# Layer 1 self-attention in a decoder kernel: half-head projections laid out by DMA, masked minimum on VectorE, probabilities scaled ahead of the turn, values stationary

## The diff under test

- The columns of the query and key weights are put in another order on the host: one projection gives the first halves of four heads, the next the second halves. The rotary products are then four whole 128x512 multiplications on VectorE for each kind and four heads (two for each projection), GpSimd subtracts and adds them, and eight DMAs on SyncE's queue bring 32 partitions each to where the heads lie in `D_qk`. ScalarE's swaps are gone.
- The causal mask is a constant in SBUF. VectorE's `tensor_tensor_reduce` adds mask and scores, scales by -1/8, writes the result to SBUF and keeps its minimum; ScalarE exponentiates in SBUF. TensorE's mask multiplication is gone, and so is the small multiplication that made the bias.
- The probabilities are scaled by GpSimd (128x768) before they are turned. In `attend` the values are the stationary side, so the output comes out turned already; ScalarE copies it to `D_aT`, and `back` is gone. `accumulate` goes into the loop of units where projections have ended.
- Scores run three units ahead of the turn instead of one, projections nine instead of five.
- The loop over the first two pairs is written out on every engine.

```diff
-    c["sin"][np.arange(128) % DH >= DH // 2] *= -1
...
+        mask = sb("mask", [128, KEYS])
...
-        D_t = even([128, 2, 2, TOK])
-        D_sw = sb("D_sw", [128, 2, TOK])
-        D_qk = even([128, 2, 2, TOK])
-        D_mx, D_nb = sb("D_mx", [128, 2, 2, 2]), sb("D_nb", [128, 2, 2, 2])
-        D_sum, D_rs = sb("D_sum", [128, 2, 2, 2]), sb("D_rs", [128, 2, 2, 2])
-        D_p = even([128, 2, 2, KEYS])
+        D_mx = sb("D_mx", [128, D_SLOTS, 2, 2])
+        D_sum, D_rs = sb("D_sum", [128, D_SLOTS, 2, 2]), sb("D_rs", [128, D_SLOTS, 2, 3])
+        D_p = even([128, D_SLOTS, 2, KEYS])
         D_pT = even([128, 2, 2, KEYS])
-        D_ao = even([128, HP, TILES, 128])
-        D_aT = even([128, 2, TOK])
+        D_qk = even([128, 2, 2, 2, TOK])
+        odd.restart(A_V_WORDS)
+        D_t = [even([128, 4, TOK]), even([128, 4, TOK]), odd([128, 4, TOK])]
+        D_aT = odd([128, AT_SLOTS, TOK])
...
         UNITS = ROWS * HP
-        AHEAD = 5
-        FREE = UNITS - 4
+        AHEAD = 3
+        EARLY = 9
+        WO_FROM = 2 * HP - EARLY
...
+        def rotated(p, m):
+            group, kind = divmod(m, 2)
+            return D_qk_in[group % 2][kind](p, 16 * 8 * (group // 2 + 1))
...
-            def project(hp, kind):
-                n = 2 * hp + kind
+            def project(n):
                 if n >= 4:
                     pe.wait_ge(*D_t_ok(p, n - 1 if n >= 6 else n - 3))
-                pe.matmul(ps[:, proj_bank(n), :], D_w[:, kind, 128 * hp:128 * hp + 128], D_xT[:], start=True, stop=True)\
-                  .then_inc(D_pr_ps.sem, 1)
+                pe.matmul(ps[:, proj_bank(n), :], D_w[:, n // 2 % 2, 128 * (n // 4 * 2 + n % 2):][:, 0:128], D_xT[:],
+                          start=True, stop=True).then_inc(D_pr_ps.sem, 1)
             def scores(u):
                 hp, r = heads_of(u)
-                banks = [2 + 2 * (u % 2) + hh for hh in range(2)]
-                pe.wait_ge(*D_exp(p, max(u - 1, 0)))
-                for bank in banks:
-                    diagonal = ps[:, bank, :].rearrange("p (a b k) -> p a b k", a=2, b=2)[:, :, 0, :]
-                    pe.matmul(diagonal, identb[:], causalb[:].unsqueeze(1).to_broadcast([128, 2, 128]),
-                              start=True, stop=True)
-                pe.wait_ge(*D_qk_ok(p, 2 * hp + 2))
+                if u >= 2:
+                    pe.wait_ge(*D_mx_ok(p, u - 1))
+                if u % 4 == 0:
+                    for kind in range(2):
+                        pe.wait_ge(*rotated(p, hp // 2 * 2 + kind))
                 for queries, keys, first in ((slice(0, 128), slice(0, 128), 0), (slice(128, SEQ), slice(0, SEQ), 128)):
                     for hh in range(2):
                         part = slice(64 * hh, 64 * hh + 64)
-                        q = D_qk[part, hp % 2, 0, SEQ * r:SEQ * r + SEQ]
-                        k = D_qk[part, hp % 2, 1, SEQ * r:SEQ * r + SEQ]
-                        mm = pe.matmul(ps[:, banks[hh], first:first + keys.stop], q[:, queries], k[:, keys],
-                                       start=False, stop=True, skip_group_check=True)
+                        q, k = (D_qk[part, hp // 2 % 2, hp % 2, kind, SEQ * r:SEQ * r + SEQ] for kind in range(2))
+                        mm = pe.matmul(ps[:, score_bank(u) + hh, first:first + keys.stop], q[:, queries], k[:, keys],
+                                       start=True, stop=True)
                 mm.then_inc(D_s_ps.sem, 1)
             def turn(u):
-                pe.wait_ge(*D_exp(p, u + 1))
+                pe.wait_ge(*D_p_ok(p, u + 1))
                 pe.wait_ge(*D_o_sb(p, u))
                 for hh in range(2):
                     for b in range(3):
-                        mm = pe.transpose(ps[:, 6 + hh, 128 * b:128 * b + 128], D_p[:, u % 2, hh, 128 * b:128 * b + 128],
-                                          ident[:])
+                        mm = pe.transpose(ps[:, 6 + hh, 128 * b:128 * b + 128],
+                                          D_p[:, u % D_SLOTS, hh, 128 * b:128 * b + 128], ident[:])
                 mm.then_inc(D_pT_ps.sem, 1)
             def attend(u):
                 hp, r = heads_of(u)
                 pe.wait_ge(*D_pT_sb(p, u + 1))
-                for hh in range(2):
-                    v = [D_v[:, 2 * r + t, 128 * hp + 64 * hh:128 * hp + 64 * hh + 64] for t in range(2)]
-                    pT = [D_pT[:, u % 2, hh, 128 * b:128 * b + 128] for b in range(3)]
-                    o = ps[:, 6 + hh, KEYS:512]
-                    pe.matmul(o[:, 0:64], pT[0], v[0], start=True, stop=True)
-                    pe.matmul(o[:, 64:128], pT[1], v[0], start=True, stop=False)
-                    mm = pe.matmul(o[:, 64:128], pT[2], v[1], start=False, stop=True)
+                for block, keys, t in ((0, 0, 0), (1, 0, 1), (2, 1, 1)):
+                    for hh in range(2):
+                        mm = pe.matmul(ps[64 * hh:64 * hh + 64, 6 + t, KEYS:512],
+                                       D_v[:, 2 * r + keys, 128 * hp + 64 * hh:128 * hp + 64 * hh + 64],
+                                       D_pT[:, u % 2, hh, 128 * block:128 * block + 128],
+                                       start=keys == 0, stop=keys == t)
                 mm.then_inc(D_o_ps.sem, 1)
+            def accumulate(hp):
+                pe.wait_ge(*D_t_ok(p, 2 * HP))
+                pe.wait_ge(*D_o_sb(p, 2 * hp + 2))
+                for t in range(TILES):
+                    mm = pe.matmul(ps[:, 1, 128 * t:128 * t + 128], D_aT[:, hp % AT_SLOTS, 128 * t:128 * t + 128],
+                                   D_wo[:, hp, :], start=hp == 0 and t == 0, stop=hp == HP - 1 and t == TILES - 1)
+                mm.then_inc(D_wo_ps.sem, 1)
+            for n in range(4):
+                project(n)
             for n in range(2 * TILES):
-                if n % 2 == 0:
-                    project(*divmod(n // 2, 2))
                 if n >= 2:
                     pe.wait_ge(*D_v_sb(p, n - 1))
                 t, half = divmod(n, 2)
                 pe.matmul(ps[:, 6 + half, :], D_xT[:, 128 * t:128 * t + 128], D_wv[:, 512 * half:512 * half + 512],
                           start=True, stop=True).then_inc(D_v_ps.sem, 1)
-            def back(hp):
-                pe.wait_ge(*D_t_ok(p, 2 * HP))
-                pe.wait_ge(*D_o_sb(p, 2 * hp + 2))
-                pe.wait_ge(*D_aT_sb(p, max(hp - 1, 0) if hp > UNITS - FREE else hp))
-                if back_bank(hp) == 2:
-                    pe.wait_ge(*D_exp(p, UNITS))
-                for t in range(TILES):
-                    mm = pe.transpose(ps[:, back_bank(hp), 128 * t:128 * t + 128], D_ao[:, hp, t, :], ident[:])
-                mm.then_inc(D_aT_ps.sem, 1)
-            def accumulate(hp):
-                pe.wait_ge(*D_aT_sb(p, hp + 1))
-                for t in range(TILES):
-                    mm = pe.matmul(ps[:, 1, 128 * t:128 * t + 128], D_aT[:, hp % 2, 128 * t:128 * t + 128], D_wo[:, hp, :],
-                                   start=hp == 0 and t == 0, stop=hp == HP - 1 and t == TILES - 1)
-                mm.then_inc(D_wo_ps.sem, 1)
-            for n in range(TILES, AHEAD):
-                project(*divmod(n, 2))
+            pe.wait_ge(*D_v_sb(p, 2 * TILES))
+            project(4)
+            project(5)
             pe.wait_ge(*D_t_ok(p, 4))
-            pe.wait_ge(*D_v_sb(p, 2 * TILES))
             scores(0)
+            scores(1)
+            project(6)
+            project(7)
+            scores(2)
+            project(8)
             for u in range(UNITS):
-                if u + 1 < UNITS:
-                    scores(u + 1)
-                early = u - FREE
-                if early >= 1:
-                    accumulate(early - 1)
                 turn(u)
-                if u + AHEAD < 2 * HP:
-                    project(*divmod(u + AHEAD, 2))
-                if early >= 0:
-                    back(early)
+                if u + AHEAD < UNITS:
+                    scores(u + AHEAD)
                 attend(u)
-            for hp in range(UNITS - FREE, HP):
-                back(hp)
-                accumulate(hp - 1)
+                if u + EARLY < 2 * HP:
+                    project(u + EARLY)
+                elif u - WO_FROM < HP - 1:
+                    accumulate(u - WO_FROM)
             accumulate(HP - 1)
...
-            def swap_halves(hp, kind):
-                n = 2 * hp + kind
-                act.wait_ge(*D_pr_ps(p, n + 1))
-                act.wait_ge(*D_qk_ok(p, max(n - 1, 0)))
-                for src, dst in ((slice(96, 128), slice(64, 96)), (slice(64, 96), slice(96, 128))):
-                    ins = act.activation(D_sw[dst, kind, :], ps[src, proj_bank(n), :], ACT.Copy, scale=-1.0)
-                ins.then_inc(D_sw_ok.sem, 1)
...
-            def exps(u):
-                act.wait_ge(*D_nb_ok(p, u + 1))
-                act.wait_ge(*D_pT_ps(p, max(u - 1, 0)))
-                act.wait_ge(*D_o_sb(p, max(u - 1, 0)))
-                for hh in range(2):
```

(224 more changed lines are left out.)

3 lines of the change are left out of this document (removed).

## The program it belongs to

```python
def _L1_attn_ref(x, gamma, beta, Wq, Wkv, Wo):
    ...
    xn = (x - mu) / jnp.sqrt(var + 1e-05) * gamma + beta
    q = xn @ Wq                                   # 128 -> 1024
    k, v = jnp.split(xn @ Wkv, 2, axis=-1)
    q, k, v = map(to_heads, (q, k, v))            # [8, 16, 256, 64]
    q = apply_rope(pos, q) * SCALE                # t * cos + rotate_half(t) * sin
    k = apply_rope(pos, k)
    sim = jnp.einsum('bhid,bhjd->bhij', q, k)
    sim = jnp.where(causal_mask, neg, sim)
    attn = jax.nn.softmax(sim, axis=-1)
    out = jnp.einsum('bhij,bhjd->bhid', attn, v)
    return out.transpose(0, 2, 1, 3).reshape(b, n, INNER) @ Wo
...
x = _layernorm(x + _L1_attn_ref(x, ...), axis=-1)
```

## The kernel as it stood

| | |
|---|---|
| median of 3 runs | 1126.17 us |
| profiled execution, its own time | 1125.15 us |
| its span in the profile | 1123.1 us |
| mean granted TensorE clock | 0.866 |
| PE busy | 899.9 us (80%) |
| DVE busy | 609.9 us (54%) |
| ACT busy | 468.3 us (42%) |
| POOL busy | 253.5 us (23%) |
| stage D of the fourth pair: first projection under way at, first turn starts at, output addition starts at | 977.57 / 992.78 / 1076.42 us |
| busy from 1000 to 1060 us: PE, DVE, ACT, POOL | 52.88, 52.43, 44.13, 26.60 us |
| granted clock from 1000 to 1060 us | 1.00 |

### One profiled run, no edit

How to read it: one execution, slowest core, us unless ns; L and a number is a source line. 1 busy time by engine, 2 the same in 40 slices (tenths; PEclk the granted TensorE clock), 3 DMA queues, 4 the chain that set the end, 5 groups by cost and what they waited for, 6 DMA issues and landing times.

```text
span 1123.1 us, 15713 instructions
## 1 busy us (share of the span) xinstructions
PE 899.9 (80%) x5600; PEld 683.2 (61%) x5600; DVE 609.9 (54%) x1453; ACT 468.3 (42%) x1133; POOL 253.5 (23%) x203
## 2 busy tenths in 40 slices
PE   5985997789868998879876998879875758788864
PEld 4874885646655775736665876736563536555653
DVE  3456454369745473358836573359923233379624
ACT  2322222268633431357734431367743202377622
POOL 3002002155320001154511001144400002255201
PEclk9777986899987996989998996989997757899977
DMA  8100000000000000000000000000000000000000
GB/s 300 60 1 10 1 1 10 10 1 1 2 1 1 13 1 10 10 1 1 1 1 1 10 1 10 1 1 1 1 1 0 10 0 1 1 1 2 1 1 9
DMA packets 11134, 13.71 MB, mean 12 GB/s; under 512 B 1318, under 2 KB 9900, under 8 KB 10668
## 3 DMA queue, kind: packets, MB, share of 16 engines
q1 hardware_dynamic: 11052, 12.66, 3.3%
HBM read 11.61 MB, written 1.05 MB: 11 GB/s over the span
## 4 chain that ended last, share of the span: by engine, by line
PE 30%; DVE 13%; issue 12%; ACT 3%; POOL 3%; POOLq 0%; DVEq 0%; ACTq 0%
DVE even L1195 3%; PE ps L1038 3%; PE ps L1088 2%; DVE even L1197 2%; PE ps L1065 2%; DVE D_mx L1204 2%; PE ps L886 1%; POOL rstd L1493 1%; PE ps L1105 1%; PE ps L879 1%; PE ps L1055 1%; PE ps L898 1%; PE ps L1076 1%; PE ps L496 1%; PE ps L862 1%
## 5 line engine op out<-in xcount | busy, mean ns | idle before, releaser
L1157 ACT ACTIVATE even<-ps,D_nb 128x128 f32<-128x128 f32 (+1 forms) x256 | 103.9, 421 | 22.6 <-DVE D_nb L1206 22.6
L1493 POOL TENSOR_TENSOR rstd<-rstd,minus_half 128x4 f32<-128x4 f32 (+1 forms) x24 | 26.8, 1115 | 361.7 <-DVE rstd L1652 361.7
L1246 POOL TENSOR_TENSOR even<-even 128x512 f32<-128x512 f32 x64 | 81.1, 1267 | 103.0 <-issue 94.1
L1195 DVE TENSOR_TENSOR even<-ps,sin_sb 32x512 f32<-32x512 f32 x128 | 87.1, 681 | 28.9 <-ACT D_sw L1141 26.6
L1239 POOL TENSOR_TENSOR even<-D_sw,sin_sb 64x512 f32<-64x512 f32 x64 | 81.0, 1265 | 58.8 <-ACT D_sw L1141 53.1
L1165 ACT ACTIVATE even<-ps 128x768 f32<-128x768 f32 x64 | 51.8, 810 | 75.0 <-PE ps L1065 75.0
L1141 ACT ACTIVATE D_sw<-ps 32x512 f32<-32x512 f32 x128 | 75.3, 589 | 14.8 <-PE ps L1038 13.0
L1065 PE MATMUL ps<-pack_A_sb,even 128*128 128x128 f32 x384 | 55.7, 282 | 29.4 <-ACT even L1157 14.9
L1038 PE MATMUL ps<-even,D_w_sb 128*128 128x512 f32 x128 | 73.2, 657 | 3.5 <-ACT even L1133 3.5
L496 PE MATMUL ps<-odd 96*128 96x33 f32 x512 | 68.4, 291 | 7.5 <-DVE x L571 6.7
L453 PEld LDWEIGHTS ps<-A_kT,even 128*128 128x128 f32 x512 | 71.5, 219 | 3.6 <-issue 3.6
(11 more groups left out here) (257 smaller groups left out, 1922.3 us busy)
## 6 DMA issues: line engine op xcount, KB each, us to landing
C_wi_sb<-in_C_wi SPq DMA_DIRECT2D x1, 2048.0 KB, 7.8
C_wo_sb<-in_C_wo SPq DMA_DIRECT2D x1, 2048.0 KB, 12.3
x<-in_x SPq DMA_DIRECT2D x5, 256.0 KB, 2.8
ctx<-in_ctx SPq DMA_DIRECT2D x4, 256.0 KB, 2.8
D_w_sb<-in_D_w SPq DMA_DIRECT2D x1, 1024.0 KB, 14.3
out<-ysum SPq DMA_DIRECT2D x4, 256.0 KB, 2.3
even<-in_F_w SPq DMA_DIRECT2D x2, 256.0 KB, 3.1
D_wv_sb<-in_D_wv SPq DMA_DIRECT2D x1, 512.0 KB, 15.1
```

The source lines that it names most:

```text
L1157: ins = act.activation(D_p[:, u % 2, hh, keys], ps[:, 2 + 2 * (u % 2) + hh, keys], ACT.Exp, bias=D_nb[:, u % 2, t, hh:hh + 1], scale=DH ** ...
L1195: dve.tensor_tensor(rows(D_t[dst, kind, 1, :]), rows(ps[src, bank, :]), sin[src, :].unsqueeze(1).to_broadcast([32, ROWS, SEQ]), ALU.mult)
L1246: pool.tensor_tensor(D_qk[:, hp % 2, kind, :], D_t[:, kind, 0, :], D_t[:, kind, 1, :], ALU.add)\
```

## Timing with the edit

New time over old: 0.9621, so faster.

The changed kernel took 1079.79 us (median of 4, 1074.1 to 1083.61) against 1123.07 us (median of 4) for the kernel before: a ratio of 0.9621, 95% interval 0.9579 to 0.9663, 43 us less. (The 1126.17 us that the forecast starts from was the median of the first three of these four.) The profiled execution has a span of 1081.6 us, against 1123.1 before. Two of the thirteen executions of the kernel before that were timed beside the first four experiments were slow ones; the comparisons there use the eleven fast ones, whose median is 1118.19 us.

A forecast was written before the change was run, and what follows sets the result against it. TensorE was to pace stage D's units at 4.1 us. Per pair, 12 us from units and 4 from the end, less 9 at the start, net 7; 28 in four, from 1126.17 to 1098 us, range 1068 to 1138.

The forecast's parts named there:

- VectorE waits for GpSimd in every unit, and the change takes that away: Stage D before: VectorE's bias multiplication takes 1.26 us behind GpSimd, pacing units at 4.88 us; the change removes this wait.
- TensorE sets the pace afterwards: Stage D's units after: TensorE 3.95 us, taken as 4.1; VectorE about 3.4, GpSimd 3.2, ScalarE 3.1.
- A unit takes 3.95 to 4.1 us: TensorE's unit in stage D: turn 0.67, copy 0.82 with 0.25 of handovers, attend 1.33, projection or output 0.89 us.
- Masked reductions 1.4 to 1.8 us, scaling 1.9 us: Per unit of stage D: VectorE's four masked reductions add 1.4 to 1.8 us; GpSimd's scaling takes 1.9 us.
- The DMA lies in the start only, and costs little: Start of stage D: one DMA, among work of about 24 us before the first turn; none counted in the units.
- The start grows by 9 us, the end shrinks by 4: Stage D, each pair: a later first turn gives back 9 us; one output multiplication left at the end saves 4 us.
- Sixteen units save 12 us a pair: Stage D's units: 16 x 0.75, 12 us saved a pair, the outputs' last turns included only in part.
- The loop is worth nothing: Loop over the first two pairs: writing it out was put at zero.

The follow-up runs named there:

- the first four experiments: Changed kernel with two DMAs a kind, 1044.68 us; with values moving, 1100.19 us; kernel before without bias multiplication, 1109.06 us; with loop written out, 1124.61 us.

## Looking back

### Why the forecast of a faster kernel was right, and why it came out faster still

The main cause: the sixteen units of the stage (a unit is the attention of two heads of one sequence) got shorter, from 4.88 us (4.33 to 4.96 in the loop) to 3.49 us, and they are more than half of the stage. Four measured steps lead from one to the other:

| step | unit, us | shown by |
|---|---|---|
| before, written-out pairs | 4.88 | trace |
| VectorE's bias multiplication gone | 4.33 | the kernel before without it took 1109.06 us, 0.9893 of the time of the whole one |
| TensorE's mask multiplications gone as well | 4.12 | the kernel before without both took 1101.49 us, 0.9814 of the time of the whole one |
| the new order and data path, values still moving (the turned probabilities stationary) | 4.02 | the changed kernel with values moving took 1100.19 us |
| values stationary | 3.49 | the changed kernel, 1079.79 us |

The first and the last step are nearly equal, 0.55 and 0.53 us. The ends of the four stages, now without the last turns of the outputs, got 21 us shorter. Against this stand two costs: the starts grew by 32 us, and the units wait for the short DMAs that lay out queries and keys, eight for each kind, so that a unit after takes 4.06 us on average (243.5 us in 60 distances), against 4.82 before (289.2 in 60). Point by point:

- *VectorE waits for GpSimd in every unit, and the change takes that away.* Right in the middle of the written-out pairs, but not in every unit: of the 64 small multiplications 18 took 1.26 to 1.28 us, ending with GpSimd's operation, and 25 took 0.17 us; in the loop about every third was held, for some 1.1 us. The units there were shorter, 4.33 to 4.96 us. Without the multiplication the unit of 4.88 us fell by 0.55 us and not by 1.26, because TensorE's chain of 4.33 us came next. The Trainium skill, "SBUF — State Buffer", section "Who interferes with whom", has it that a VectorE `tensor_scalar` in a two-port mode and a GpSimd instruction exclude each other, the later one blocked until the first ends; the trace agrees, with 1.26 us for what took 0.17 us elsewhere, and the reductions from PSUM were not blocked.
- *TensorE sets the pace afterwards.* Right for the normal unit, in which it is busy for 3.45 of 3.50 us; in eight of the units and in the starts the DMA queue of SyncE set the pace.
- *A unit takes 3.95 to 4.1 us.* This step missed: the normal unit takes 3.49 us. The forecast put attend's twelve passes (two for each float32 multiplication) at the rate of the output multiplication, eight in 0.89 us, so 1.33 us. They take 0.81 us, 0.067 each, and that is the difference: in a unit with a projection the other terms came within 0.1 us. Both have 128 moving columns; what differs is the stationary side, 64 columns here and 128 there, and with values moving, 128 stationary and 64 moving columns, the passes took 0.11 us each again, and the kernel 20 us more (34 us more in the stage; 13 of them were made up outside of it, where VectorE twice waited 6.65 us behind a GpSimd product in the changed kernel and not in this one). So the rate went with the stationary side, not with what moves. That run also writes both heads to all 128 partitions, where the changed kernel writes each to its own 64; what this does by itself was not tried. The Trainium skill, "TensorE: Matmul & The Clock Gate", section "LDWEIGHTS (loading the stationary operand)", gives the time of a load as its columns over 1.2, in ns, thus an estimate of 107 ns for 128 columns and 53 ns for 64; the trace agrees: twelve loads of 64 columns were under way for 0.63 us, and twelve of 128, with values moving, for 1.42 us. A pass over 64 stationary columns, 0.067 us, is above the load alone.
- *Masked reductions 1.4 to 1.8 us, scaling 1.9 us.* Both too high, and off the path of a normal unit: the four reductions with their reads of the minimum span 1.2 us, the scaling took 1.47 us. The product of 512 columns took 1.27 us on GpSimd, so time did not go in proportion to columns there (the 768 have a broadcast factor, the 512 two full operands).
- *The DMA lies in the start only, and costs little.* This missed too, in the other direction: in the units the forecast put it at nothing. It counted a transfer in the start and not the issues. Each DMA costs 0.59 us of SyncE's queue; 16 fill 10.02 us at the start, and eight more fill 4.95 us before each new group of heads. With two large DMAs instead of eight, of the same bytes, the kernel took 1044.68 us: the short DMAs cost 35 us, 25.7 of them in the units and 9.5 in the starts. Part of it is the clock: eight units waited 2.1 to 3.15 us for a DMA, and in four of them TensorE's granted clock was 0.64 to 0.79 instead of 1.00, and the unit lasted 7.12 to 9.37 us instead of 5.61 to 5.70. The large ones leave the heads in the wrong places, so this is the price of the issues and not a better kernel; a right layout with fewer of them was not tried. The Trainium skill, "DMA: Bandwidth & Descriptors", section "Rules for kernel authors", says to coalesce many small transfers into one; the runs agree, at 64 KB against 256 KB.
- *The start grows by 9 us, the end shrinks by 4.* Nearly right: 7.5 to 8.6 and 5.2 us.
- *Sixteen units save 12 us a pair.* They saved 10.2, 10.0, 9.6 and 15.9, 11.4 on average. That this is so near is luck: attend was put some 34 us too dear over the four pairs (0.53 us in each of 64 units), and the 35 us of the issues were left out. With the DMA costs gone the kernel took 1044.68 us, below the forecast's range of 1068 to 1138. The pairs differ because the units before lasted 4.33 to 4.96 us in the loop, and because the fourth pair after kept the full clock in both of its long units, 5.70 and 5.67 us, where the third had 8.18 and 9.37 us.
- *The loop is worth nothing.* Writing it out alone made the kernel before 0.6% slower (1.003 to 1.009), 6.4 us; the profile puts 4.8 us more into stage D, where the units lost the faster rhythm that they had in the loop.

The forecast was 1098 us and the time 1079.79. Of these 18 us, 6 are the stage: 28 forecast against 34.4. Another 5 are the point of departure: the forecast started from 1126.17 us, and the two profiled executions have spans of 1123.1 and 1081.6 us. The last 7 lie outside the changed stage (686.2 to 679.1 us), and their cause is open. The kernels with the loop had 686 to 688 us there in their profiles; those without it had 677 to 679, if the 13.3 us of waiting that the one with values moving missed are added to its 665.5. That points to the loop, but the timed comparison of the loop alone shows a loss. The granted clock moved as well: from the first stage D to the second 152.3 us passed before at a clock of 0.85, and 144.6 after at 0.89; from the second to the third it was 144.6 us at 0.88 before and 148.6 at 0.84 after.

### What to carry to other kernels

Find what ends the wait of the pacing engine, and then ask for the engine behind it: removing 1.26 us of waiting gave 0.55. Where a stream of float32 multiplications is short, try the side with fewer columns as the stationary one: 64 stationary and 128 moving columns took 0.067 us a pass, the other way round 0.11. Count DMAs by issue, not only by bytes: with 64 short ones in each pair the changed kernel took 35 us more than with 16 of the same bytes in all. And look at the granted clock behind a wait: a wait of some 2 to 3 us lengthened a unit by 2.1 us where the clock stayed at 1.00, and by about 4.5 us where it fell. A forecast that comes near by two errors that cancel shows it only when each is measured alone.

### What the runs showed of the hardware

- A DMA from SBUF to SBUF on SyncE's queue held the queue for 0.59 us (median, 0.51 at least and 1.9 at most) when it moved 64 KB in 32 partitions, and for 0.465 us (median) when it moved 256 KB in 128 partitions; they landed 2.0 and 2.3 us after. The issue with more bytes was not the dearer one.
- VectorE's `tensor_tensor_reduce` with the scores in PSUM, the mask and the result in SBUF took 0.28 us for 128 columns and 0.42 for 256, each followed by a read of the minimum of 0.08 us that overlaps the next; GpSimd worked at the same time, and neither was held up.
- GpSimd's product of 128x768 elements in place with a broadcast factor took 1.47 us, one of 128x512 took 1.27.
- VectorE's four `tensor_scalar` operations of a layer norm took 7.76 us when a GpSimd product of 7.24 us had started 0.07 us ahead of them, and 1.11 us when they started first.
- After a wait of TensorE of 2.2 to 3.15 us for a DMA its granted clock fell in four units (0.64 to 0.79); attend then took 1.55 us instead of 0.88 and a projection 2.03 instead of 1.12. After waits of 2.1 to 2.3 us in four others it stayed at 1.00.
